# A message-passing kernel on one core: the expansion stage with whole-group edge stores and h2 made on VectorE

## The chip, the cores and the metric

The kernel runs on one core of one Trainium2 chip. The metric is the device time of one execution in microseconds, median of the runs. In the profile the engines are PE (TensorE), DVE (VectorE), ACT (ScalarE), POOL (GpSimd) and SP (SyncE); DMAs are issued from the queues of SP, ACT and POOL.

## What is computed

The reference has 50,000 nodes with 64 features and 50,000 edges, sorted by destination. The first layer normalizes and averages over neighbours three times; the second is an attention layer with a gated update.

```python
h = jnp.maximum(_layernorm(x, axis=-1), 0.0)
x = x + _L0_gnn_ref(h, edge_weight, edge_index)        # three sweeps of x[src]*w summed over dst
h = jnp.maximum(_layernorm(x, axis=-1), 0.0)           # h2 below
x = x + _L1_gnn_ref(h, edge_index, edge_attr_16, ...)
# inside L1, per edge, with src and dst exchanged in role:
feat = jnp.concatenate([x[src], edge_weights, x[dst]], axis=1)
h = jax.nn.relu(feat @ W_att1.T + b_att1)
scores = (h @ W_att2.T + b_att2)[:, 0]                 # softmax over the edges of one src
msg = jax.ops.segment_sum(alpha[:, None] * lin_x[dst], src, num_segments=num_nodes)
# then a GRU step on (x, msg); nodes without edges keep x
```

## The kernel before

Rows come in 392 tiles of 128, and 8 tiles make a group: there are 49 groups (NC), and a group of 64 features is 256 KB. The work falls into these stages: tables and the first normalization (to 280 us), three sweeps (each 392 gathers on POOL, 112 batches of matmuls on PE), the expansion (1875 to 2412 us, with its first rows made from 1853 us), and the attention (to the end).

The change is in the expansion and in the tables that steer it. In it four things run beside each other.

- **h2.** ACT makes the second layer's input h2 = relu(x * scale + shift) for each group, 8 activations of 128x64 (`relu`, L691 to L700), six groups ahead of the edges. DVE adds it to x for the rows of nodes that keep their value (`default_rows`, L1463). SP stores h2 to `t_h2` and the sum to `out` (L495, L497). The buffers H2 and OD have two places each.
- **Edges.** A staircase of 784 steps walks through node tiles and edge tiles at once; 7 steps are a batch, and there are NQ = 112. For each batch SP loads the 7 rows of relative positions to all partitions (`t_rel`, L473) and one group of `t_h2` rows (L484), both in `for_batch`. DVE turns the positions into one-hot matrices (`turned_hots`, L1480; four places in `hotf`). PE multiplies: an opening matmul (L946), 7 matmuls of f32 which show as 14 records (L948), a closing one (L950), at offsets which it reads from the table `steps_t`. The sums stand in the four banks of `acc`.
- **The store of edges.** After each batch ACT copies a bank to one of four places EX (L716) and stores 256 KB to `t_dst` (L720); if the group of edges did not end with this batch, the copy takes a bank that is not used and the store goes to spare rows behind the table (DUMMY). There are 113 copies and 113 stores.
- **Source rows.** POOL gathers the 392 tiles of source rows from `t_xr` into `big` (`gather`, L519, called at L582), 8 for each group, after `n_o` of this group. It waits for nothing else in that loop. Before it stands the wait for the stored rows of `t_xr` (`rows_store`, L461), after it the wait for all edge stores (`ex_s`), then the fix gather and the attention's gathers.

Order is set by hand, in each engine's queue. SP's loop over i stores h2 and out of group i, and then calls `for_batch(i - 3)`, so waits of the one hold up the other. In `for_batch(q)` SP waits until batch q-3 is finished on PE and until load q-1 has landed:

```python
if q >= 3:
    sp.wait_ge(ex_done, q - 2)
if q:
    sp.wait_ge(ex_h[(q - 1) % 4], 16 * ((q - 1) // 4 + 1))
```

A batch that needs only one group of t_h2 rows still issues its load, into an idle place behind the four places of the ring (table entry 14, IDLE). ACT, before the store of batch t, waits for that of t-1:

```python
act.wait_ge(ex_out, t + 4)
if t:
    act.wait_ge(ex_s[(t - 1) % 4], 16 * ((t - 1) // 4 + 1))
```

DVE's queue is `default_rows(0)`, `default_rows(1)`, the last group's second normalization (`second_norm(48)`, L1426 to L1444), and then for each g `default_rows(g)` and `turned_hots(g - 4)`. The sums `partial` (L1408 to L1412) are four operations of 128x512 that DVE runs back to back for each group in the third sweep. The step tables are written by one-partition operations at L1200 to L1223 and in `edge_tables` (L1257 to L1280).

## Time and profile before

| | |
|---|---|
| median of the runs | 3479.58 us |
| runs | 3478.7, 3479.58, 3489.2 us |
| the profiled execution | 3482.05 us, its span 3480.3 us |
| busy: PE, POOL, DVE, ACT | 67%, 67%, 61%, 34% of the span |
| expansion, first half (1883 to 2130 us) | DMA share 1.03, PE busy 156.64 us of 247 |
| expansion, second half (2130 to 2396 us) | DMA share 0.85, PE busy 222.15 us of 266 |

The span is the time from the first to the last record of the execution; a little lies around it. A share of busy time is an average over stages with different limits, so the stage is read by its chain: the work that ended last, followed back from step to step. In brackets behind a row of the timeline stands how long the engine was idle before it and what ended this. "issue" is time in which nothing that the profile shows was waited for. The DMA share is the mean over the 16 DMA engines of the time in which their packets were under way; it can exceed 1 by a little.

### The profile page before, as it was taken

How to read it: one execution, taken by the hardware profiler on the slowest of the kernel's cores; microseconds unless marked ns; L12 is line 12 of the kernel's file. 1: busy time of each engine (PE TensorE's matmuls, PEld its weight loads, DVE VectorE, ACT ScalarE, POOL GpSimd, SP SyncE). 2: the span in 40 equal slices, each digit the busy share in tenths (PEclk: the TensorE clock that was granted, in tenths of full speed). 3: DMA queues.
4: the chain of work that ended last, by engine and by line, in shares of the span. 5: the costliest groups of instructions: out<-in, count | busy, mean ns of one | idle time of the engine just before them, and what ended most of it. 6: DMA issues, size and time to landing. Idle time of an engine off the chain costs nothing.

```text
span 3480.3 us, 54513 instructions
## 1 busy us (share of the span) xinstructions
PE 2326.3 (67%) x11346; PEld 2069.5 (59%) x11347; DVE 2131.5 (61%) x6979; ACT 1192.2 (34%) x4176; POOL 2347.2 (67%) x2372
## 2 busy tenths in 40 slices
PE   3224777776787876677774667886767666666664
PEld 1214777775777775666673556775655555555553
DVE  6997555554555545998784222111777777777776
ACT  7860111111111111111114663112555554555553
POOL 0006777776777766777773777776677777777775
PEclk7555555555555555555555555555887788778777
DMA  7029222221222223774448999886111111111110
GB/s 158 1 76 146 53 50 53 50 53 43 50 53 50 54 56 95 211 211 136 140 143 237 260 260 228 205 211 141 22 25 24 23 24 25 24 24 25 25 23 16
DMA packets 457319, 322.25 MB, mean 93 GB/s; under 512 B 320145, under 2 KB 354446, under 8 KB 457138
## 3 DMA queue, kind: packets, MB, share of 16 engines
q1 hardware_dynamic: 243122, 176.17, 19.0%
q0 software_dynamic: 75328, 76.20, 12.1%
q10 hardware_dynamic: 138688, 68.17, 6.8%
q14 instruction: 154, 1.26, 0.1%
q8 instruction: 27, 0.44, 0.1%
HBM read 191.73 MB, written 136.45 MB: 94 GB/s over the span
## 4 chain that ended last, share of the span: by engine, by line
POOL 38%; issue 21%; DMA 19%; PE 6%; DVE 3%; SPq 2%; ACT 1%; POOLq 1%; ACTq 0%; DVEq 0%
POOL space L519 29%; POOL out_dram L523 9%; DMA space<-t_y,srct_i 7%; DMA space<-t_h 6%; PE psum L900 4%; DMA t_dst<-work 3%; DMA t_dst<-space 3%; PE psum L948 1%; DMA space<-t_dst,lst 1%; SPq L482 1%; DVE scr L1562 1%; SPq L480 1%; PE psum L995 0%; ACT space L782 0%; DVE scr L1553 0%
## 5 line engine op out<-in xcount | busy, mean ns | idle before, releaser
L519 POOL DMA_INDIRECT space<-t_y,srct_i x1176 | 1158.4, 985 | 604.6 <-issue 327.4
L900 PE MATMUL psum<-space 128*128 x4704 | 1089.9, 424 | 0.1
L900 PEld LDWEIGHTS psum<-space 128*128 128x128 f32 x4704 | 1028.8, 330 | 15.6 <-issue 0.2
L1398 DVE TENSOR_SCALAR space<-iota_n,drel,space 128x128 f32<-128x128 f32 x2352 | 643.9, 361 | 527.5 <-PE psum L902 519.0
L674 ACT ACTIVATE space<-psum,space 128x64 f32<-128x64 f32 x1176 | 257.4, 330 | 1360.4 <-PE psum L902 1360.3
L523 POOL DMA_INDIRECT out_dram<-scr,lst x392 | 417.3, 1064 | 139.1 <-issue 118.3
L519 POOL DMA_INDIRECT big<-t_xr,lst x392 | 387.1, 988 | 177.2 <-issue 133.2
L519 POOL DMA_INDIRECT space<-t_dst,lst x392 | 377.1, 962 | 119.5 <-issue 116.1
L948 PE MATMUL psum<-space 128*128 x1568 | 363.3, 425 | 0.0
L948 PEld LDWEIGHTS psum<-space 128*128 128x128 f32 x1568 | 342.8, 330 | 4.9
L976 PE MATMUL psum<-rhs,work 128*128 128x144 f32 x784 | 244.6, 409 | 150.9 <-ACT work L761 150.9
L898 PE MATMUL psum<-zeros_b 128*128 128x64 bf16 x336 | 78.1, 233 | 392.4 <-POOLq L574 224.3
L898 PEld LDWEIGHTS psum<-zeros_b 128*128 128x128 bf16 x336 | 35.2, 105 | 461.5 <-issue 461.5
L976 PEld LDWEIGHTS psum<-rhs,work 128*128 128x128 f32 x784 | 194.0, 294 | 164.7 <-issue 138.2
L995 PE MATMUL psum<-rhs_n,space 128*128 128x320 f32 x784 | 232.0, 446 | 38.5 <-DVE space L1576 19.3
L1576 DVE TENSOR_TENSOR space<-psum,bias_n 128x320 f32<-128x320 f32 x392 | 190.7, 491 | 69.2 <-PE psum L995 54.3
L977 PE MATMUL psum<-rhs_e,work 113*128 113x144 f32 x784 | 228.6, 387 | 0.0
L1480 DVE TENSOR_SCALAR space<-space,node_of 128x896 f32<-128x896 bf16 x112 | 80.1, 715 | 241.2 <-DMA space<-t_rel 240.8
L995 PEld LDWEIGHTS psum<-rhs_n,space 128*128 128x128 f32 x784 | 145.0, 192 | 110.1 <-ACT space L740 32.6
L977 PEld LDWEIGHTS psum<-rhs_e,work 113*128 113x128 f32 x784 | 191.5, 288 | 0.0
L964 PE MATMUL psum<-ident,space 128*128 128x128 f32 x392 | 69.1, 329 | 161.4 <-DMA space<-t_dst,lst 161.4
L964 PEld LDWEIGHTS psum<-ident,space 128*128 128x128 f32 x392 | 52.8, 166 | 188.1 <-issue 176.1
(383 smaller groups left out, 2943.7 us busy)
## 6 DMA issues: line engine op xcount, KB each, us to landing
t_y<-space ACTq DMA_DIRECT2D x147, 256.0 KB, 2.4
space<-t_h SPq DMA_DIRECT2D x113, 256.0 KB, 3.2
work<-t_y SPq DMA_DIRECT2D x98, 256.0 KB
space<-t_rel SPq DMA_DIRECT2D x112, 224.0 KB, 3.9
space<-t_y,srct_i POOLq DMA_INDIRECT x1176, 2.5
t_dst<-space ACTq DMA_DIRECT2D x57, 256.0 KB
t_dst<-work ACTq DMA_DIRECT2D x56, 256.0 KB, 4.0
t_y<-space SPq DMA_DIRECT2D x49, 256.0 KB, 2.1
```

What stands on the lines that cost most here:

```text
L519: pool.indirect_dma_start(out=dst_ap, out_offset=None, in_=table, in_offset=bass.IndirectOffsetOnAxis(ap=idx, axis=0)).then_inc(s, 16)
L523: pool.indirect_dma_start(out=table, out_offset=bass.IndirectOffsetOnAxis(ap=idx, axis=0), in_=src_ap, in_offset=None, bounds_check=bound, ...
L674: S.activation(Y[m][:, i * D:(i + 1) * D], acc[:, (GC * m + i) * D:(GC * m + i + 1) * D], ACT.Copy, scale=scale[:, bass.ds(c, 1)]).then_in ...
L898: T.matmul(acc[:, bass.ds(off[2 * B], D)], zeros_b, zeros_b[:, 0:D], start=True, stop=False)
L900: T.matmul(acc[:, bass.ds(off[B + i], D)], hotf[m][:, i * P:(i + 1) * P], ring_w[:, bass.ds(off[i], D)], start=False, stop=False)
L948: T.matmul(acc[:, bass.ds(off[i], D)], hotf[m][:, i * P:(i + 1) * P], ring_h[:, bass.ds(off[B + i], D)], start=False, stop=False)
L964: mm = T.transpose(psT[i // 4][:, (i % 4) * P:(i % 4 + 1) * P], G4[k][:, i * WG:i * WG + P], ident[:, :])
L976: T.matmul(o, ftS[h][:, i * P:(i + 1) * P], rhs1[:, :], start=True, stop=False)
L977: T.matmul(o, eaT[h][:, :], rhs_e[:, i * H1:(i + 1) * H1], start=False, stop=True).then_inc(at_h, 1)
L995: T.matmul(banks[i % 3][:, 0:5 * D], ftG[k % 2][:, i * P:(i + 1) * P], rhs_n[:, :], start=True, stop=True).then_inc(gr_m, 1)
L1398: v.tensor_scalar(hotf[m][:, i * P:(i + 1) * P], iota_n[:, :], drel[:, c:c + 1], wst[:, c:c + 1], ALU.is_equal, ALU.mult).then_inc(s.hot, 1)
L1576: v.tensor_tensor(gates[k % 2][:, i, :], banks[i % 3][:, 0:5 * D], bias_n[:, :], ALU.add).then_inc(gr_p, 1)
```

## The change

ACT no longer stores after each batch, but once for each whole group of edges: a loop of 49 copies and stores, each of which waits until PE has done the batch that ends the group. The numbers of these batches stand in a third row of counts in `done_t`. A bank is emptied to the place EX of the same number. ACT does not wait for the store before; it waits only until place m is free. PE waits for `ex_out` only as far as the groups that it begins need it (a third value beside `ends`). The spare rows behind `t_dst` are gone.

DVE makes h2 as well (`node_rows`): a product and a sum with broadcast operands, one operation that applies the relu and adds x, and a relu in place. ACT's `relu` is gone.

SP waits for load q-2 in place of q-1, so that two are in flight, and a load that is not needed goes to one of two idle places by the parity of q (table entry 22). PE reads 16 offsets of a batch in one go, not 14. The tables change with it.

```diff
@@ tables
-        t_dst = dram("t_dst", [NP + GC * P, WE])
+        t_dst = dram("t_dst", [NP, WE])
-        ring_h = edge_s[:, 4 * B * P:4 * B * P + IDLE + GW]
+        ring_h = edge_s[:, 4 * B * P:4 * B * P + IDLE + 2 * GW]
@@ SP, for_batch
-                if q:
-                    sp.wait_ge(ex_h[(q - 1) % 4], 16 * ((q - 1) // 4 + 1))
-                else:
+                if q >= 2:
+                    sp.wait_ge(ex_h[(q - 2) % 4], 16 * ((q - 2) // 4 + 1))
+                elif q == 0:
                     sp.wait_ge(ex_h0, 16)
+                    sp.wait_ge(n_x, NC)
-                    sp.wait_ge(n_h, GC * (i + 1))
+                    sp.wait_ge(n_h, i + 1)
@@ POOL, ahead of the attention
-                pool.wait_ge(ex_s[m], 16 * (28 + int(m == 0)))
+                pool.wait_ge(ex_s[m], 16 * (12 + int(m == 0)) + 1)
@@ ACT: relu and store_edges go (L691 to L726); in their place
+            def empty_edges(c, m, w, u):
+
+                act.wait_ge(ex_done, w & 127)
+                act.wait_ge(ex_s[m], 16 * u + 1)
+                S.copy(EX[m], acc[:, GW * m:GW * m + GW]).then_inc(ex_out, 1)
+                act.wait_ge(ex_out, c + 5)
+                act.dma_start(t_dst[bass.ds(c * (GC * P), GC * P), 0:D].rearrange("(t p) f -> p t f", p=P),
+                              EX[m].rearrange("p (t f) -> p t f", f=D)).then_inc(ex_s[m], 16)
+            act.wait_ge(n_x, NC)
+            with act.Fori(0, 12) as t:
...
+                for m in range(4):
+                    empty_edges(4 * t + m, m, ws[m], t)
@@ PE
-                    _, off = nc.values_load_multi_w_load_instructions(steps_t[0:1, bass.ds(ROW * t, 2 * B)], engines=(PEE,),
+                    _, off = nc.values_load_multi_w_load_instructions(steps_t[0:1, bass.ds(ROW * t, 2 * B + 2)], engines=(PEE,),
-                    pe.wait_ge(ex_out, t + 1)
+                    pe.wait_ge(ex_out, ends[2] & 63)
@@ DVE, tables
+            link(v.tensor_copy(st_r[:, :, 20], st_r[:, :, 16]))
+            link(v.tensor_copy(same_i, iota_s[0:1, 0:NQ]))
+            link(v.tensor_scalar(same_i, same_i, 1, 9, ALU.bitwise_and, ALU.logical_shift_left))
+            link(v.tensor_scalar(idle_i, turn_i, -1.0, 1.0, ALU.mult, ALU.add))
+            link(v.tensor_tensor(idle_i, idle_i, same_i, ALU.mult))
+            link(v.tensor_tensor(st_r[:, :, 22], idle_i, st_r[:, :, 2 * B], ALU.add))
+            link(v.tensor_copy(row_t[:, 2 * NQ:3 * NQ], by7(et_row)[:, :, B - 1]))
-            for n in range(2):
+            for n in range(3):
+            link(v.tensor_scalar(done_t[0:1, 2 * P:3 * P], ps[7][0:1, 2 * P:3 * P], 1.0, float(NQ), ALU.add, ALU.min))
@@ DVE, default_rows becomes node_rows
-                dve.wait_ge(n_h, GC * (g + 1))
                 if g >= 2:
+                    dve.wait_ge(n_hs[k], 16 * (g // 2))
                     dve.wait_ge(n_os[k], 16 * (g // 2))
-                v.tensor_tensor(OD[k].rearrange("p (t f) -> p t f", f=D), bigt[:, g * GC:(g + 1) * GC, 0:D],
-                                H2[k].rearrange("p (t f) -> p t f", f=D), ALU.add).then_inc(n_o, 1)
+                link(v.tensor_tensor(h2, x2, bigt[:, a:b, D:D + 1].to_broadcast([P, GC, D]), ALU.mult))
+                link(v.tensor_tensor(h2, h2, bigt[:, a:b, D + 1:W2].to_broadcast([P, GC, D]), ALU.add))
+                v.scalar_tensor_tensor(out=o, in0=h2, scalar=0.0, in1=x2, op0=ALU.max, op1=ALU.add).then_inc(n_o, 1)
+                dve.wait_ge(n_o, g + 1)
+                v.tensor_scalar(H2[k], H2[k], 0.0, None, ALU.max).then_inc(n_h, 1)
```

## Rows read from the trace of the kernel before

**Rows 1.** the profile's page, the chain that ended last, share of the span

```profile
POOL 38%; issue 21%; DMA 19%; PE 6%; DVE 3%; SPq 2%; ACT 1%; POOLq 1%; ACTq 0%; DVEq 0%
```

**Rows 2.** busy us (x instructions), granted PE clock, DMA share, GB/s, by stretch

```profile
1883.00:2130.00 247.00, 156.64 (x728) 145.26 (x729) 60.39 (x89) 145.04 (x389) 185.56 (x185) 0.50 1.03 259
2130.00:2396.00 266.00, 222.15 (x1034) 205.97 (x1033) 46.98 (x65) 37.51 (x64) 195.77 (x202) 0.50 0.85 208
```

**Rows 3.** the chain in order of time in the expansion: start us, length us

```profile
1910.83 4.15 DMA space<-t_h
...
2408.16 2.72 DMA t_dst<-space
```

**Rows 4.** timeline of POOL, end of the expansion: start us, length us

```profile
2394.94 1.06 POOL L519 DMA_INDIRECT big<-t_xr,lst  x1 [0.30 <-issue]
2411.73 0.94 POOL L519 DMA_INDIRECT space<-t_xr,fix_idx  x1 [15.72 <-DMA t_dst<-space]
```

**Rows 5.** the page's costliest groups: busy us, mean ns, idle before and releaser

```profile
L523 POOL DMA_INDIRECT out_dram<-scr,lst x392 | 417.3, 1064 | 139.1 <-issue 118.3
...
L519 POOL DMA_INDIRECT space<-t_dst,lst x392 | 377.1, 962 | 119.5 <-issue 116.1
```

**Rows 6.** timeline of PE, openings of two batches of the third sweep

```profile
1784.53 0.23 PE L898 MATMUL psum<-zeros_b 128*128 128x64 bf16 x1
...
1788.07 0.23 PE L898 MATMUL psum<-zeros_b 128*128 128x64 bf16 x1
```

**Rows 7.** timeline of SP's queue, one step of the first half

```profile
2010.45 0.33 SPq L495 DMA_DIRECT2D t_h<-work  x1
...
2011.60 0.69 SPq L473 DMA_DIRECT2D space<-t_rel  x1
```

**Rows 8.** DMA issues, 1868 to 2130 us: count, KB, median us to landing

```profile
space<-t_h SPq DMA_DIRECT2D x48, 256.0 KB, 4.3
...
space<-t_rel SPq DMA_DIRECT2D x48, 224.0 KB, 5.1
```

**Rows 9.** tile big: duration ns min/median/max, first and last start us

```profile
L519 POOL DMA_INDIRECT big<-t_xr,lst x392: 941/947/1523, 1875.4 to 2394.9; - x196
```

**Rows 10.** timeline of DVE and POOL, a gather that was held

```profile
2011.06 0.68 DVE L1480 TENSOR_SCALAR space<-space,node_of 128x896 f32<-128x896 bf16 x1
...
2011.25 1.31 POOL L519 DMA_INDIRECT big<-t_xr,lst  x1 [0.30 <-issue]
```

**Rows 11.** POOL and DVE, 1875 to 2130 us, then 1350 to 1560 us

```profile
L519 POOL DMA_INDIRECT big<-t_xr,lst x191 | 191.8, 1004 | 107.0 <-issue 63.0 <-DMA t_xr<-big 43.7 <-DVE work L1469 0.3
...
L1469 DVE TENSOR_TENSOR work<-big,work 128x512 f32<-128x512 f32 x45 | 31.2, 694 | 177.5 <-ACT work L699 177.5
...
L519 POOL DMA_INDIRECT space<-t_y,srct_i x154 | 164.3, 1067 | 46.9 <-issue 44.5 <-DMA space<-t_y,srct_i 2.4
...
L1411 DVE SCALAR_TENSOR_TENSOR big<-big,work 128x512 f32<-128x512 f32 x40 | 27.7, 693 | 1.4
```

**Rows 12.** groups by form, whole span, the nearest 128x512 tensor_scalar

```profile
L1299 DVE TENSOR_SCALAR work<-work 128x512 uint32<-128x512 uint32 x16 | 7.0, 440 | 0.0
```

**Rows 13.** timeline, start of the expansion

```profile
1853.50 1.11 DVE L1430 BATCH_NORM_STATS2 tl<-big 128x6 f32<-128x64 f32 x8
...
1858.84 0.69 DVE L1426 TENSOR_TENSOR big<-big,space 128x512 f32<-128x512 f32 x1
...
1866.13 0.38 SPq L461 DMA_DIRECT2D t_xr<-big  x1
...
1875.38 0.95 POOL L519 DMA_INDIRECT big<-t_xr,lst  x1 [43.70 <-DMA t_xr<-big]
```

**Rows 14.** timeline of POOL, two of the three long gaps

```profile
2028.81 0.95 POOL L519 DMA_INDIRECT big<-t_xr,lst  x1 [5.65 <-issue]
...
2328.92 0.95 POOL L519 DMA_INDIRECT big<-t_xr,lst  x1 [4.73 <-issue]
```

**Rows 15.** timeline of DVE, after the step tables

```profile
231.91 0.57 DVE L1227 TENSOR_SCALAR space<-psum 128x392 f32<-128x392 f32 x1 [2.44 <-PE psum L871]
```

More of the change, by code:

```diff
@@ L688, in _ @@
                 empty(48, 0, ws[0], 12)
-            def relu(g):
-                k = g % 2
-                act.wait_ge(n_norm, max(c for c in range(len(LN2) - 1) if LN2[c] <= g) + 1)
-                if g >= 2:
-                    act.wait_ge(n_hs[k], 16 * (g // 2))
-                    act.wait_ge(n_o, g - 1)
-                for i in range(GC):
-                    c = GC * g + i
-                    S.activation(H2[k][:, i * D:(i + 1) * D], bigt[:, c, 0:D], ACT.Relu,
-                                 bias=bigt[:, c, D + 1:D + 2], scale=bigt[:, c, D:D + 1]).then_inc(n_h, 1)
@@ L722, in _ @@
-            for g in range(ACT_LEAD):
-                relu(g)
-            for t in range(NQ + 1):
-                store_edges(t)
-                if t + ACT_LEAD < NC:
-                    relu(t + ACT_LEAD)
+            def empty_edges(c, m, w, u):
[5 more added lines that the diff above has]
+                              EX[m].rearrange("p (t f) -> p t f", f=D)).then_inc(ex_s[m], 16)
@@ new lines, in _ @@
+            for m in range(4):
+                act.sem_inc(ex_s[m], 1)
+            act.wait_ge(n_x, NC)
+            with act.Fori(0, 12) as t:
+                _, ws = nc.values_load_multi_w_load_instructions(done_t[0:1, bass.ds(4 * t + 2 * P, 4)], engines=(ACTE,),
+                                                                 min_val=1, max_val=NQ, skip_runtime_bounds_check_because=COUNTED)
+                for m in range(4):
+                    empty_edges(4 * t + m, m, ws[m], t)
+            act.wait_ge(ex_done, NQ + 1)
@@ L729, in _ @@
+            _, ws = nc.values_load_multi_w_load_instructions(done_t[0:1, 2 * P + 48:2 * P + 49], engines=(ACTE,), min_val=1, max_val=NQ,
+                                                             skip_runtime_bounds_check_because=COUNTED)
+            empty_edges(48, 0, ws[0], 12)
             act.wait_ge(at_d, 1)
@@ L873, in _ @@
             pe.wait_ge(tops_ready, 1)
-            T.matmul(ps[5][:, 0:2 * NQ], ones[0:1, :], row_t, start=True, stop=True).then_inc(tops_used, 1)
+            T.matmul(ps[5][:, 0:3 * NQ], ones[0:1, :], row_t, start=True, stop=True).then_inc(tops_used, 1)
             pe.wait_ge(tops_ready, 2)
-            for k in range(2):
+            for k in range(3):
                 mm = T.transpose(ps[7][0:1, k * P:(k + 1) * P], count[:, k:k + 1], ident[:, :])
@@ L1192, in _ @@
             st_r = steps_t.rearrange("a (q w) -> a q w", w=ROW)
-            last_i, prev_i, turn_i, same_i = [et_i[:, (3 + n) * NQ:(4 + n) * NQ] for n in range(4)]
+            idle_i, last_i, prev_i, turn_i, same_i = [et_i[:, (2 + n) * NQ:(3 + n) * NQ] for n in range(5)]
             def by7(t):
@@ L1275, in edge_tables @@
                     link(v.tensor_scalar(st_r[:, :, 18 + n], same_i, float(IDLE), None, ALU.add))
-                link(v.tensor_scalar(turn_2, turn_i, float(IDLE - NOTHING), float(NOTHING - IDLE), ALU.mult, ALU.add))
-                link(v.tensor_tensor(st_r[:, :, 22], st_r[:, :, 19], turn_2, ALU.add))
-                link(v.tensor_scalar(same_i, prev_i, -float(NC), float(GC * P), ALU.add, ALU.mult))
-                link(v.tensor_tensor(same_i, same_i, turn_i, ALU.mult))
-                link(v.tensor_scalar(st_r[:, :, 20], same_i, float(DUMMY), None, ALU.add))
             cur = [0]
@@ L1482, in _ @@
             for g in range(2):
-                default_rows(g)
+                node_rows(g)
             second_norm(NC - 1)
             for g in range(2, NC):
-                default_rows(g)
+                node_rows(g)
                 if g > EX_LAG:
```

46 lines of the change are left out of this document (13 added, 33 removed).

## The prediction

> **What bounds the kernel now.** I read the profile in this order: the chain that ended last, then the stage in which the edited lines run (busy time by stretch), then the chain and the timeline at that stage's end and start, then the groups of instructions there.
>
> The chain is 38% POOL and 19% DMA [rows 1]: the kernel is paced by the GpSimd queue, which issues some 2,350 indirect DMAs of about 1.25 us each. The change touches one stage, the expansion, from 1875 us to 2412 us, and there the chain leaves POOL. In it PE turns t_h2 rows into one row for each edge, batch by batch (112 batches), while POOL gathers the source rows into `big` (392 gathers). The stretches in [rows 2] show two halves. Up to about 2130 us the DMA engines are full (share 1.03) and PE is idle 37% of the time; there the chain is made of loads of t_h, 4.15 us for the one shown (48 such pieces) [rows 3], because SP lets only one be in flight. From 2197 us it is made of stores to t_dst of 2.7 to 4.6 us, one for each batch (53 pieces), because ACT waits for store t-1 before it issues store t. The last lands at 2408.16 + 2.72 = 2410.88 us [rows 3].
>
> The other strand of that stage decides what the edit is worth. POOL's 392 gathers run from 1875.4 to 2394.94 + 1.06 = 2396.00 us; POOL is then idle for 15.72 us, until the last edge store lands, and begins the attention stage at 2411.73 [rows 4]. The attention is POOL's again: 392 gathers of 962 ns and 392 scatters of 1064 ns, each followed by 0.3 us of issue, with only 139.1 - 118.3 = 20.8 us of other waiting in the scatters [rows 5]. So the end moves with the time at which POOL can begin it, and **an edge strand that ends earlier gains at most 15.4 us** (15.72 less the 0.3 of issue that stays) as long as the gathers end where they do.
>
> **The edge strand after the change.** It needs to end before 2396 us, 15 us earlier, and the parts give more. (1) Stores: 49 groups instead of 113, and ACT no longer waits for the previous store. In the second half the batch then costs what PE needs: consecutive batches of the third sweep, same matmuls, start 1788.07 - 1784.53 = 3.54 us apart [rows 6]. I take 3.65. Before it was about 266/64 = 4.16 us, 64 being the batches in that stretch (1034 of 16 records each) [rows 2]. (2) Two loads in flight in place of one. A load of 4.3 us and SP's issues no longer set the first half. (3) DVE makes h2 in four operations. That makes a new loop: the hots of a batch wait for its t_rel load, the next h2 stands behind them in DVE's queue, and SP waits for that h2 before it issues the next t_rel load. Its length for two steps is 1.15 us from SP's h store to its t_rel issue [rows 7], 5.1 us for the load to land [rows 8], 0.7 us for the hots, about 2.65 us for h2: 9.6 us, 4.8 us a step. The DMA load gives about the same: a t_dst store of 256 KB for 0.44 of the steps instead of for each takes 0.14 MB off some 1.4 MB (259 GB/s in 5.4 us), 4.8 us. So 4.8 us in place of 5.4.
> The strand starts as before, at about 1883 us: 46 steps of 4.8 and 67 of 3.65 end at 1883 + 221 + 245 = 2349 us, 2353 with the store. With no gain at all in the first half it would be about 2380. **Both are before the gathers end**, so the 58 us that the strand gains are mostly slack, and what is late next is POOL.
>
> **What it does to POOL.** Three terms.
> (a) The idle 15.4 us go.
> (b) DVE gets more to do beside the gathers, and that costs them time. An undisturbed gather takes 947 ns [rows 9]. The timeline shows a hold: a gather takes 1.31 us, 0.36 more, when the hots operation starts 0.19 us before it [rows 10]. The mean makes it a price: with one tensor_tensor and one hots operation in each step, 191 gathers take 1004 ns, 191 x 0.057 = 10.9 us over some 49 groups, 0.22 a group; in the third sweep, where DVE runs four 0.69 us operations back to back for each of 40 groups, 154 gathers take 1067 ns, 154 x 0.120 = 18.5 us, 0.46 a group [rows 11]. The new h2 is such a chain: two tensor_tensor and one scalar_tensor_tensor at 0.69 us and one tensor_scalar over 128x512, for which the nearest row has 0.44 us [rows 12]; 2.51 us in place of 2.76, so 0.46 x 2.51/2.76 = 0.42. Extra: 0.42 - 0.22 = 0.20 us a group, **49 x 0.20 = 9.8 us**. The bounds: 0, if the chain meets the gathers in their insensitive middle, and 49 x (0.72 - 0.22) = 24.5 us, if each group holds two gathers by the 0.36 us of [rows 10]. It can't be under 0, as no DVE operation on these tiles is taken away. I take 9.8, as the sweep's rows are the same pattern. The hots operations stay at 112.
> (c) The start. After the last normalization SP stores the rows on which the gathers wait: last y4 sum at 1858.84, store issued at 1866.13, first gather 1875.38 [rows 13]. DVE is idle before 1858.84, waiting for ACT's relu; now it fills this with two h2 groups, from 1853.50 + 1.11 = 1854.6 on: 2 x 2.65 us end at 1859.9, 1.1 us later. Against that, h2 stores 2 and 3, which now follow the store of the rows at once, come some 3 us after it, and its 9.2 us to landing shrink by about that 1.1 us. I take 0, with bounds of -1 and +1.1.
> The three stalls of 4.7 to 5.7 us in the gathers, about every 118 of them (two are shown) [rows 14], are left as they are: no event of the trace ends them. Their bound is -15 us if they come from the DMA load, 0 if not; I take 0, since the second and third come at share 0.85 and are as regular as the first.
>
> A rule of the Trainium skill speaks against this edit (page "SBUF — State Buffer", section "Who interferes with whom"): a DVE operation with two SBUF inputs contends with a GpSimd operation that reads SBUF, a tensor_scalar in its two-port mode with any, and the loser waits for the whole instruction. ScalarE, from which the work is taken, is not part of that contention by the page. The held gather of [rows 10] agrees; taken literally, for every gather that a chain meets, it would put the sum near the upper end above, some 15 us over my figure; the means of [rows 11] speak for much less.
>
> **Covered parts.** The seven small DVE operations added to the step tables (about 0.27 us each, 1.9 us) stand before a wait of 2.44 us for PE [rows 15], so nothing; without the cover 1.9 us. The third count (about 0.7 us) stands before the first sweep's tables, which POOL reads only at its fourth group, while PE's first batch needs eight landed gathers first: nothing. PE reads 16 offsets instead of 14 and three ends instead of two in a sequencer that runs ahead: 0. Idle loads going to two places is what lets two be in flight. ACT's waits for n_x and for ex_done hold only its own queue, in which the relu no longer stands; attention on ACT begins with source rows that need the last gather to land.
>
> **The sum.** POOL's last gather ends at 2396.0 + 9.8 = 2405.8; 0.3 of issue, attention from 2406.1 instead of 2411.73: -5.6 us. The profiled execution took 3482.05 us (span 3480.3), so 3476.4; the median shown, 3479.58, is 2.5 lower, giving **3474.0 us**. The runs of before lie within 3478.7 to 3489.2, and 0.3%, 10.4 us, is what a measurement of this kernel can tell from no change.
>
> **Rivals.**
> 1. The stalls of the gathers go too, as SP and ACT move less: 15.4 idle + 14 of stalls - 9.8 = -20 us, 3460 us. For: none is seen in the emptier sweeps and attention. Against: their even spacing. Chance 0.12.
> 2. The edge strand still ends last (the new loop on DVE is longer than 4.8 us, or PE waits for ACT to free a bank): a first half of 6.0 us a step (2159 us) and a second of 3.8 gives 2414 + 3, about +3 us against now, 3483 us. Against: both would have to be worse than the rows say. Chance 0.06. Or the edit does not do what it says and the order of loads stays as it is, but h2 on DVE costs: no change, 3480 us. Chance 0.04.
> 3. Slower: a gather that meets DVE's chain waits for all four operations, as the gaps between them are only 0.03 us. A chain of 2.6 us then costs 1.3 us a group on average, 49 x (1.3 - 0.22) = 53 us, less 15.4: +37 us, 3517 us. It turns the gain into a loss from 0.31 us extra a group, and passes 0.3% from 0.53. Against: 0.46 in all in the sweep. Chance 0.06.
>
> **How the numbers follow.** The forecast case (POOL bounds the stage, extra hold 0 to 24.5 us) has 0.72. Its own range is 3474.0 - 9.8 - 1 = 3463 to 3474.0 + 14.7 + 1.1 = 3490. I cut the high end, reached only at twice the hold of the sweep's rows, to 3485, and extend the low end to 3459 for the first rival. Faster by over 0.3% (below 3469): rival 1 with 0.12 and the lower part of the forecast case, extra hold under 5 us, 0.12, so 0.24. Slower by over 0.3% (over 3490): 0.06 and a sliver, 0.07. Within: 0.69.
>
> **What would show it.** In the profile after: no idle time of POOL before the fix gather beyond 0.3 us, and first attention gather near 2406 us (if it still waits for a t_dst store, rival 2); the last edge store near 2353 us; gather mean in the first half about 1.05 us against 1.004 (at 1.2 or more, rival 3); PE batches 3.6 to 3.8 us apart in the second half and about 4.8 in the first; first source gather within 1 us of 1875.4; three stalls (fewer, rival 1). The prediction fails if the extra hold is far from 0.2 us a group, as everything else on POOL's path is taken as it stands.

## The result, and the profile of the changed kernel

| | before | after |
|---|---|---|
| median of the runs | 3481.53 us (3474.79 to 3494.43, 6 runs) | 3461.80 us (3459.78 to 3463.31, 6 runs) |
| profiled execution, its span | 3482.05, 3480.3 us | 3462.72, 3460.9 us |

The ratio is 0.9933, with a 95% interval of 0.9916 to 0.9951: the kernel is 0.67% faster. The forecast was 3474.0 us, so "within 0.3%" was the case I held likeliest, and it is not what happened. The time lies inside the range, 12 us below the forecast.

The span is 19.4 us shorter. This section splits it for this one pair of executions; the next one says how far each part repeats. From the page of after, the chain and the groups of POOL (busy us, mean ns, idle before and releaser), against [rows 1] and [rows 5]:

```profile
POOL 39%; issue 21%; PE 12%; DMA 11%; DVE 5%; SPq 1%; ACT 1%; POOLq 1%; DVEq 0%; ACTq 0%
...
L521 POOL DMA_INDIRECT out_dram<-scr,lst x392 | 411.5, 1050 | 140.2 <-issue 118.2
L517 POOL DMA_INDIRECT big<-t_xr,lst x392 | 390.4, 996 | 177.2 <-issue 132.4
L517 POOL DMA_INDIRECT space<-t_dst,lst x392 | 376.5, 960 | 119.5 <-issue 119.5
```

The same group of the source gathers on the page of the kernel before:

```profile
L519 POOL DMA_INDIRECT big<-t_xr,lst x392 | 387.1, 988 | 177.2 <-issue 133.2
```

The timeline of after at the points of [rows 13], [rows 14] and [rows 4], with the last edge store:

```profile
1857.78 0.68 DVE L1408 TENSOR_TENSOR big<-big,space 128x512 f32<-128x512 f32 x1
...
1865.07 0.38 SPq L458 DMA_DIRECT2D t_xr<-big  x1
...
2028.27 0.94 POOL L517 DMA_INDIRECT big<-t_xr,lst  x1 [4.39 <-issue]
...
2387.98 0.40 ACTq L694 DMA_DIRECT2D t_dst<-space  x1
...
2390.78 0.19 DVE L1484 MEMSET work<- 128x1 f32 x2 [14.20 <-DMA t_dst<-space]
...
2396.42 0.94 POOL L517 DMA_INDIRECT big<-t_xr,lst  x1 [0.30 <-issue]
2397.66 0.94 POOL L517 DMA_INDIRECT space<-t_xr,fix_idx  x1 [0.30 <-issue]
```

What the reader is to see:

- **The turn.** POOL's idle before the fix gather is 0.30 us, not 15.72. The attention begins at 2397.66 and not at 2411.73, 14.07 us earlier.
- **The start.** The last rows' normalization begins 1.1 us earlier (1857.78 against 1858.84), and so does the first gather (the tile's first start, below).
- **The hold.** 392 gathers are busy for 390.4 us in place of 387.1: +3.3 us in this pair. Two further profiles of the kernel before, below, show 390.4 as well.
- **The stalls.** All three are still there: 4.39, 4.46 and 5.49 us, 0.9 us less in sum than before (5.65, 4.83, 4.73). In both kernels they come after 113, 226 and 339 gathers, so every 113 gathers, and not every 118 as the prediction has it.

So -1.1 + 3.3 - 0.9 - 15.4 = -14.1 us, which is the shift of the attention's start. The remaining 5.4 us come after it: from the fix gather to the end of the span it took 1068.6 us before and 1063.2 now. The scatters (L521) are 5.8 us less busy.

```profile
L517 POOL DMA_INDIRECT big<-t_xr,lst x392: 938/945/1402, 1874.3 to 2396.4; - x196
```

That is tile `big` of after (duration min/median/max in ns, first and last start), against [rows 9]. The edge strand (the work from the loads of t_h2 rows to the stores of edges), in busy us (x instructions) by stretch, in the columns of [rows 2]:

```profile
1883.00:2130.00 247.00, 177.57 (x827) 164.64 (x826) 141.58 (x226) 12.88 (x22) 186.77 (x185) 0.50 0.96 248
2130.00:2396.00 266.00, 206.64 (x961) 191.68 (x961) 41.08 (x63) 15.81 (x27) 195.70 (x201) 0.50 0.61 159
```

PE is 21 us busier in the first stretch, and 15 us less busy in the second, where it has fewer batches left. In the second DMA fell from 0.85 to 0.61, and yet PE is idle for 59 us of it, 9 of them behind its last batch. How its batches begin shows the group of PE's opening matmuls, 2105 to 2385 us, idle time before them and what ended it, first before, then after:

```profile
L946 PE MATMUL psum<-zeros_b 128*128 128x64 bf16 x67 | 15.5, 232 | 53.4 <-issue 20.6 <-ACT work L716 12.4 <-DMA space<-t_h 11.3
```

```profile
L927 PE MATMUL psum<-zeros_b 128*128 128x64 bf16 x65 | 15.1, 232 | 56.1 <-issue 48.5 <-DVE space L1467 3.2 <-ACT work L692 2.2
```

The waits for ACT and for loads went, as they should; the pauses did not get shorter. They are now "issue", time in which PE waited for nothing in the profile.

### The profile page after: what moved, and what is told of

Its sections match the earlier page's. It is cut to its first block, busy times and chain, and to the rows that moved or that the text cites. A ratio compares the mean times of both kernels' runs of the same rounds, so it can differ in the third digit from the quotient of the medians.

```text
span 3460.9 us, 53808 instructions
## 1 busy us (share of the span) xinstructions
PE 2327.8 (67%) x11347; PEld 2071.7 (60%) x11348; DVE 2213.7 (64%) x7131; ACT 1018.3 (29%) x3720; POOL 2342.2 (68%) x2372
## 4 chain that ended last, share of the span: by engine, by line
POOL 39%; issue 21%; PE 12%; DMA 11%; DVE 5%; SPq 1%; ACT 1%; POOLq 1%; DVEq 0%; ACTq 0%
POOL space L517 27%; POOL out_dram L521 11%; DMA space<-t_y,srct_i 6%; PE psum L929 5%; PE psum L881 5%; DMA space<-t_rel 4%; DVE space L1380 1%; DVE tl L1412 1%; DVE work L1454 0%; DVE work L1455 0%; DVE work L1453 0%; PE psum L927 0%; PE psum L976 0%; DVE big L1408 0%; PE psum L879 0%
## 5 line engine op out<-in xcount | busy, mean ns | idle before, releaser
L517 POOL DMA_INDIRECT big<-t_xr,lst x392 | 390.4, 996 | 177.2 <-issue 132.4
L521 POOL DMA_INDIRECT out_dram<-scr,lst x392 | 411.5, 1050 | 140.2 <-issue 118.2
L879 PE MATMUL psum<-zeros_b 128*128 128x64 bf16 x336 | 78.2, 233 | 390.6 <-POOLq L572 215.3
L1467 DVE TENSOR_SCALAR space<-space,node_of 128x896 f32<-128x896 bf16 x112 | 79.3, 708 | 309.0 <-DMA space<-t_rel 307.7
```

What stands on the lines that cost most here:

```text
L517: pool.indirect_dma_start(out=dst_ap, out_offset=None, in_=table, in_offset=bass.IndirectOffsetOnAxis(ap=idx, axis=0)).then_inc(s, 16)
L521: pool.indirect_dma_start(out=table, out_offset=bass.IndirectOffsetOnAxis(ap=idx, axis=0), in_=src_ap, in_offset=None, bounds_check=bound, ...
L879: T.matmul(acc[:, bass.ds(off[2 * B], D)], zeros_b, zeros_b[:, 0:D], start=True, stop=False)
```

## The experiments

Times are given against the kernel before on the same chip. "Edge store" is the time at which ACT issues the last one; "turn" is POOL's idle ahead of the fix gather; "pace" is the mean distance of the t_rel loads 45 to 111 on SP's queue, 66 batches; "attention" is the span from the fix gather on. All from the profiled execution of each.

| kernel | median, ratio (95%) | first, last gather's end | edge store | turn | pace | attention |
|---|---|---|---|---|---|---|
| before | 3481.53 | 1875.4, 2396.0 | 2408.2 | 15.72 | 4.09 | 1068.6 |
| after | 3461.80, 0.9933 (0.9916 to 0.9951) | 1874.3, 2397.4 | 2388.0 | 0.30 | 4.21 | 1063.2 |
| after, again | 3467.53, 0.9949 (0.9929 to 0.9969) | 1878.0, 2401.6 | 2391.6 | 0.30 | 4.22 | 1064.5 |
| h2_on_act | 3468.41, 0.9952 (0.9933 to 0.9971) | 1878.4, 2395.7 | 2386.2 | 0.30 | 4.11 | 1070.0 |
| long_relu | 3470.50, 0.9955 (0.9936 to 0.9974) | 1875.4, 2403.0 | 2389.8 | 0.30 | 4.20 | 1064.3 |
| h2_only | 3472.01, 0.9963 (0.9950 to 0.9975) | 1875.8, 2398.8 | 2398.1 | 2.89 | 4.11 | 1067.9 |
| one_load | 3469.05, 0.9951 (0.9938 to 0.9964) | 1873.9, 2395.5 | 2389.5 | 0.30 | 4.19 | 1064.9 |
| stores_alone | 3466.10, 0.9953 (0.9937 to 0.9970) | 1875.0, 2395.4 | 2389.1 | 0.30 | 4.08 | 1069.2 |
| pool_lands | 3464.38, 0.9934 (0.9912 to 0.9957) | 1879.8, 2389.1 | 2393.4 | 7.87 | 4.20 | 1067.2 |
| offsets14 | 3476.36, 0.9976 (0.9964 to 0.9987) | 1876.6, 2400.2 | 2405.2 | 8.60 | 4.40 | 1067.1 |
| ends4 | 3478.07, 0.9979 (0.9968 to 0.9990) | 1878.6, 2400.2 | 2406.3 | 9.72 | 4.39 | 1067.3 |
| lands_ends4 | 3477.61, 0.9975 (0.9962 to 0.9987) | 1875.3, 2383.1 | 2403.1 | 23.58 | 4.39 | 1067.6 |
| packed16_2 | 3462.72, 0.9941 (0.9927 to 0.9954) | 1875.5, 2396.1 | 2382.2 | 0.30 | 4.11 | 1064.5 |
| lands_packed | 3452.50, 0.9909 (0.9894 to 0.9924) | 1875.8, 2384.7 | 2382.0 | 1.08 | 4.11 | 1065.0 |

The changed kernel taken again beside the last two gave 3467.04 us (0.9952, 0.9938 to 0.9965). The kernel before, profiled twice more (executions of 3490.9 and 3490.5 us), had a turn of 17.69 and 18.75 us, an attention of 1067.9 us both times, and the first gather at 1879.6 and 1878.8. So the start of the expansion wanders by some 4 us between executions of one kernel, more than the 1.1 us that I read from one pair, and differences of under about 4 us between two spans are not read here unless a term inside the stage shows them.

The busy time of the gathers wanders too. The second profile of the kernel before has this line, and the third 390.4 us as well, against 387.1 us in the first:

```profile
L519 POOL DMA_INDIRECT big<-t_xr,lst x392 | 390.4, 996 | 177.6 <-issue 133.2
```

The changed kernel has 390.4, 390.4 and 390.7 us in its three profiles. So what the change adds to the gathers lies between 0 and 3.6 us, and the +3.3 us of the first pair is near its upper end. The attention is 5.4 us shorter in the first pair and 3.3 to 3.4 us by the other profiles (1067.9 against 1064.5 and 1064.6).

**The price of h2 on VectorE: h2_on_act.** The changed kernel with h2 back on ACT, ahead of the edge copies by six groups, and with one DVE addition a group as before. ACT's loop over the groups is written out for this.

```diff
-                link(v.tensor_tensor(h2, x2, bigt[:, a:b, D:D + 1].to_broadcast([P, GC, D]), ALU.mult))
-                link(v.tensor_tensor(h2, h2, bigt[:, a:b, D + 1:W2].to_broadcast([P, GC, D]), ALU.add))
-                v.scalar_tensor_tensor(out=o, in0=h2, scalar=0.0, in1=x2, op0=ALU.max, op1=ALU.add).then_inc(n_o, 1)
-                v.tensor_scalar(H2[k], H2[k], 0.0, None, ALU.max).then_inc(n_h, 1)
+                v.tensor_tensor(OD[k].rearrange("p (t f) -> p t f", f=D), bigt[:, g * GC:(g + 1) * GC, 0:D],
+                                H2[k].rearrange("p (t f) -> p t f", f=D), ALU.add).then_inc(n_o, 1)
@@ ACT, in the loop of the edge copies
+                    relu_to(16 * (4 * t + m + 1) // 7 + 6)
```

> The changed kernel with h2 back on ACT: 8 relu activations a group, placed in ACT's queue ahead of the stores by batch number, DVE adds x only. Stores of whole groups and two loads in flight stay. The prediction's step (three more DVE operations a group cost the gathers 0.20 us a group, 9.8 us) expects the source gathers to end some 10 us earlier, near 2387, and the kernel near 3452. The rival reading of the two profiles (the added operations cost 3 us in all, since a held gather falls into step with the chain) expects them to end 1 to 4 us earlier, near 2394. In both cases the edge strand must not end later than that; its first half then lacks the DVE loop and lasts 4.7 us a step or less by the one, as the DMA load sets it, or 4.8 again by the other.

Its page has for the gathers, against 390.4 to 390.7 us in the executions of the changed kernel:

```profile
L517 POOL DMA_INDIRECT big<-t_xr,lst x392 | 386.7, 987 | 174.2 <-issue 130.3
```

So three operations more in each of 49 groups cost the gathers 3.7 us by this comparison, 0.08 us a group and not 0.20. It is the largest figure that the pairs give: stores_alone (387.6 us, h2 on ACT) against one_load (389.9, h2 on DVE) gives 2.3 us, and the kernel before (387.1, 390.4, 390.4) against h2_only (390.6) 0.2 to 3.5. The price is 0 to 0.08 us a group; that it is far from 0.20 is clear of the noise, its own size is not. The attention takes the saving back: with h2 on ACT it is the longest of all, 1070.0 us. In sum there is no difference in time.

**Why so little: long_relu.** The timeline of POOL and DVE in the changed kernel shows how a gather is held. Start and length in us:

```profile
1897.54 0.69 DVE L1455 SCALAR_TENSOR_TENSOR work<-work,big 128x512 f32<-128x512 f32 x1
1897.89 1.15 POOL L517 DMA_INDIRECT big<-t_xr,lst  x1 [0.30 <-issue]
1898.26 0.43 DVE L1457 TENSOR_SCALAR work<-work 128x512 f32<-128x512 f32 x1
1899.07 0.69 DVE L1467 TENSOR_SCALAR space<-space,node_of 128x896 f32<-128x896 bf16 x1 [0.37 <-DMA space<-t_rel]
1899.35 1.22 POOL L517 DMA_INDIRECT big<-t_xr,lst  x1 [0.30 <-issue]
1899.67 0.69 DVE L1453 TENSOR_TENSOR work<-big 128x512 f32<-128x512 f32 x1
1900.39 0.69 DVE L1454 TENSOR_TENSOR work<-work,big 128x512 f32<-128x512 f32 x1
1900.87 1.02 POOL L517 DMA_INDIRECT big<-t_xr,lst  x1 [0.30 <-issue]
1901.11 0.69 DVE L1455 SCALAR_TENSOR_TENSOR work<-work,big 128x512 f32<-128x512 f32 x1
1901.84 0.43 DVE L1457 TENSOR_SCALAR work<-work 128x512 f32<-128x512 f32 x1
1902.20 0.94 POOL L517 DMA_INDIRECT big<-t_xr,lst  x1 [0.30 <-issue]
```

Take the first gather. At its start L1455 has 1898.23 - 1897.89 = 0.34 us to go, and the gather takes 0.21 us over its 0.94. The others: 0.41 to go, +0.28; 0.21 to go, +0.08; 0.07 to go, nothing. Each time it is what is left of that one operation, less about 0.12 us. The operations that follow in the same gather cost nothing, although the chain runs on. And the gathers fall in step with the chain. An undisturbed gather with its pause takes 1.25 us; a held one ends so that the next gather starts 1.13 us (1.25 - 0.12) after the end of the operation that held it, whatever was left of that one. L1454 ends at 1901.08 and the next gather starts 1.12 us later; by then L1455 is over, and L1457, being of 0.43 us, has 0.07 us left, less than the 0.12 that cost nothing. In the whole expansion 29 gathers start under L1457, with 0.05 to 0.07 us of it left, and none is held.

A tensor_scalar holds at a second place too. In the same view L1467 starts 0.36 us after a gather, with no operation under the gather's start, and it takes 0.22 us over:

```profile
1913.85 1.16 POOL L517 DMA_INDIRECT big<-t_xr,lst  x1 [0.30 <-issue]
1914.21 0.69 DVE L1467 TENSOR_SCALAR space<-space,node_of 128x896 f32<-128x896 bf16 x1 [1.54 <-DMA space<-t_rel]
```

If the short last operation is what keeps the price down, the same relu as a 0.69 us operation must cost, as some 0.33 us of it is then left:

```diff
-                v.tensor_scalar(H2[k], H2[k], 0.0, None, ALU.max).then_inc(n_h, 1)
+                v.scalar_tensor_tensor(out=H2[k], in0=H2[k], scalar=0.0, in1=H2[k], op0=ALU.max, op1=ALU.max).then_inc(n_h, 1)
```

> The changed kernel with the last of the four h2 operations, the relu in place (0.43 us, ends before the gather behind it needs anything), made a scalar_tensor_tensor with two tile inputs (0.69 us), same result. If gathers fall into step with the chain, this operation now reaches into the start of a gather in most groups, 0.2 us each: the sum of gather times in the expansion rises from 390 us by 6 to 10 us and the attention starts as much later. If the price goes by the length of the chain alone, as the prediction had it (0.46 us for 2.76 us of operations), it rises by 49 x 0.04 = 2 us.

```profile
L517 POOL DMA_INDIRECT big<-t_xr,lst x392 | 396.9, 1012 | 175.4 <-issue 130.7
```

The gathers take 6.5 us more than in the changed kernel, for 49 x 0.26 = 12.7 us of DVE time. The timeline of long_relu has the same chain as above, up to its last operation:

```profile
1898.64 0.69 DVE L1454 TENSOR_TENSOR work<-work,big 128x512 f32<-128x512 f32 x1
1899.12 1.02 POOL L517 DMA_INDIRECT big<-t_xr,lst  x1 [0.30 <-issue]
1900.09 0.69 DVE L1457 SCALAR_TENSOR_TENSOR work<-work 128x512 f32<-128x512 f32 x1
1900.45 1.15 POOL L517 DMA_INDIRECT big<-t_xr,lst  x1 [0.30 <-issue]
```

The gather at 1900.45 has 0.33 us of L1457 to wait out and takes 0.21 us over its 0.94. Of the 22 gathers that start under L1457 in this kernel, all but one are held by some 0.2 us: 4.4 us of the 6.5. The edit changes the kind of the operation as well as its length, but a tensor_scalar under a gather's start holds it in the same way (L1467 above, 0.41 to go, +0.28), so it is the length that counts. 0.26 us of DVE time more in each group costs 0.13 us here; the chain in place of the one addition, 2.50 - 0.69 = 1.81 us more, had cost 0.08 at most. So the price of this chain lies in where its last operation ends against the gathers, and not in its length.

**Which part ends the wait at the turn: h2_only, stores_alone, one_load.** The kernel before with h2 on DVE and nothing else (ACT's part of the edit; DVE and SP change as in the diff above):

```diff
@@ ACT, the loop of copies and stores
-            for g in range(ACT_LEAD):
-                relu(g)
+            act.wait_ge(n_x, NC)
             for t in range(NQ + 1):
                 store_edges(t)
-                if t + ACT_LEAD < NC:
-                    relu(t + ACT_LEAD)
```

> The kernel before with h2 on DVE alone: 113 copies and stores on ACT, one load in flight, as before. The edge strand's second half keeps its chain of stores, 4.17 us a batch; the last edge store lands at 2411 or, if the new loop on DVE (t_rel load, hots, next h2, next t_rel load; 4.8 us a step) is hidden behind the 5.4 us of the load chain, within 3 us of that. POOL idles before the attention as before, less what the added DVE operations cost its gathers (3 us by the profile after, 10 us by the prediction), which is hidden here. Time as before, 3478 to 3484 us. If ACT's relu between copies and stores was what slowed the stores of the first half, the strand ends up to 10 us earlier.

The edge store is issued 10 us earlier (2398.1), at the same pace in the second half (4.11 and 4.09): all of it comes in the first half, where ACT's eight activations a group no longer stand between its copies. That they are the cause is argued; no run takes them away and nothing else. 2.89 us of the turn stay.

The other parts alone, whole-group stores with h2 on ACT and one load in flight (h2_on_act together with the edit below):

> Stores of whole groups alone: h2 stays on ACT and one load of t_h2 rows is in flight, as in the kernel before. If the fewer stores carry the gain (one load in flight cost nothing beside them), the strand ends near 2390, POOL's gathers end last at about 2396, and the time is that of the changed kernel with h2 on ACT, 3464 to 3469 us. If it takes two of the three parts, the strand ends later than the gathers and the time lies between 3469 and 3480 us.

The edge store comes at 2389.1, 19 us earlier, and the turn is 0.30. So either part alone brings most of the gain: 0.9963 and 0.9953 against 0.9933 to 0.9952 for all of it. What the strand gains beyond the end of the gathers is slack. The gain of the strand lies in the first half alone: in the second the pace is 4.09 us a batch before and 4.21 after.

The changed kernel with one load in flight:

```diff
-                if q >= 2:
-                    sp.wait_ge(ex_h[(q - 2) % 4], 16 * ((q - 2) // 4 + 1))
-                elif q == 0:
+                if q >= 1:
+                    sp.wait_ge(ex_h[(q - 1) % 4], 16 * ((q - 1) // 4 + 1))
+                else:
```

> The changed kernel with one load of t_h2 rows in flight again (SP waits for load q-1). The first half goes back to at least the 5.4 us a step of load latency and issues, now with the new loop on DVE beside it: 46 x 0.6 = 28 us later, so the last edge store lands near 2391 + 28 = 2419 and the attention begins there: +21 us, 3483 us, the whole gain gone. If the two loads were not what shortened the first half but the fewer stores, the strand still ends before the gathers (2397) and the time stays within 3 us of the changed kernel.

Edge store 2389.5 against 2388.0, the same time: two loads in flight and the second idle place bring nothing beside the DVE chain, as the loop over t_rel, DVE and SP sets the pace there. The chain of waits of the changed kernel has 21 loads of t_rel between 1883.11 and 2073.30 us, one every 9.5 us (two steps), where that of before had loads of t_h [rows 3]. With h2 on ACT, where this loop does not exist, the second load does help: from the first gather to t_rel load 45 it is 220.7 us in h2_on_act and 229.2 in stores_alone. It is slack there too.

**The pace of the second half: offsets14, ends4, packed16_2.** The pauses of PE are "issue", time for which the profile shows no wait. What PE's sequencer does between two batches is to read the offsets from the step table, 16 and 3 values now, 14 and 2 before. Three sizes more:

```diff
@@ offsets14: 14 + 3
-                    _, off = nc.values_load_multi_w_load_instructions(steps_t[0:1, bass.ds(ROW * t, 2 * B + 2)], engines=(PEE,),
+                    _, off = nc.values_load_multi_w_load_instructions(steps_t[0:1, bass.ds(ROW * t, 2 * B)], engines=(PEE,),
@@ ends4: 16 + 4
-                    _, ends = nc.values_load_multi_w_load_instructions(steps_t[0:1, bass.ds(ROW * t + 18, 3)], engines=(PEE,),
+                    _, ends = nc.values_load_multi_w_load_instructions(steps_t[0:1, bass.ds(ROW * t + 18, 4)], engines=(PEE,),
@@ packed16_2: 16 + 2, the third value in the low bits of the second
+                link(v.tensor_scalar(same_i, same_i, float(IDLE), None, ALU.add))
+                link(v.tensor_tensor(st_r[:, :, 19], same_i, st_r[:, :, 20], ALU.add))
-                    pe.wait_ge(ex_out, ends[2] & 63)
+                    pe.wait_ge(ex_out, ends[1] & 63)
-                    T.matmul(acc[:, bass.ds(ends[1], D)], zeros_b, zeros_b[:, 0:D], start=False, stop=True).then_inc(ex_done, 1)
+                    T.matmul(acc[:, bass.ds(ends[1] & 3584, D)], zeros_b, zeros_b[:, 0:D], start=False, stop=True).then_inc(ex_done, 1)
```

> The changed kernel with 14 offsets read by PE in one go instead of 16. The second half of the edge strand runs at 4.45 us a batch where the prediction had 3.65, with gaps of 0.35 to 1.8 us ahead of a batch whose loads and hots landed long before. If PE's sequencer reading its table sets these gaps, they change with the number read (14 is one more instruction of reading, so longer gaps by some tenths of a us, strand end 10 to 20 us later, and POOL would wait for it: up to +10 us). If not, nothing moves: 3459 to 3464 us.

> The changed kernel with PE reading four values in its second table read, not three (the fourth is not used). The smallest gap ahead of a batch is 0.25 us with reads of 14 and 2 values, 0.34 with 16 and 3, 0.56 with 14 and 3, so the read sizes stand on PE's path. If odd sizes are what costs, 16 and 4 gives a smallest gap of 0.1 to 0.25 and the strand ends 5 to 15 us earlier than 2391; the time does not move, as POOL's gathers end last (3460 to 3468 us). If only the number of values counts, the gap grows to about 0.45 and the strand ends 7 us later, at POOL's end or just behind it.

> The changed kernel, but PE's third end value is packed into the second (low six bits), so PE reads 16 + 2 values for a batch and not 16 + 3, and masks one more. Theory A (the reads of PE's sequencer set the shortest pause ahead of a batch, and the pair 16 + 2 is the one of the sweeps, whose batches are 3.54 us apart): shortest pause about 0.25 us and not 0.34, second half of the edge strand about 6 us shorter (66 batches), last edge store issued about 6 us earlier. Theory B (each register operation counts as much as a read): shortest pause 0.34 us or more, nothing gained. Under both POOL's gathers end the expansion, so the time is that of the changed kernel within 2 us.

The shortest pauses ahead of a batch, in the timelines of PE, are 0.23 us before (14 + 2), 0.34 after (16 + 3), 0.21 for 16 + 2, and 0.56 for 14 + 3 and for 16 + 4. One row each of packed16_2 and of offsets14:

```profile
2193.03 0.23 PE L927 MATMUL psum<-zeros_b 128*128 128x64 bf16 x1 [0.21 <-issue]
```

```profile
2194.17 0.23 PE L927 MATMUL psum<-zeros_b 128*128 128x64 bf16 x1 [0.57 <-issue]
```

So the reads are on the strand's path. Neither case expected for ends4 came: its pause is as long as that of offsets14. With 14 + 3 and 16 + 4 the shortest pause is 0.22 us longer, 14.5 us in 66 batches, and the edge store comes 14 to 15 us later, counted from the first gather (528.6 and 527.7 us behind it, against 513.7). That is past the gathers, and the turn opens again, by 8.60 and 9.72 us. The diff's "16 offsets, not 14" is therefore no detail: without it the ratio is 0.9976, with it 0.9933 to 0.9952, 8 us or more. It is not the number of values alone that counts, as 17 cost more than 19. What else does was not tried.

**The stalls: pool_lands, lands_ends4, lands_packed.** POOL waits, before each group, for the landing of the group two before:

```diff
                 pool.wait_ge(n_o, g + 1)
+                if g > 1:
+                    m = (g - 2) % 4
+                    pool.wait_ge(SW[0].g[m], 16 * GC * (12 + int(m == 0) + (g - 2) // 4 + 1))
                 pool.sem_inc(order, 1)
                 for c in range(g * GC, (g + 1) * GC):
-                    gather(bigt[:, c, :], t_xr, srcs_i[:, c:c + 1], NP - 1, xs_g)
+                    gather(bigt[:, c, :], t_xr, srcs_i[:, c:c + 1], NP - 1, SW[0].g[g % 4])
@@ ACT, ahead of the attention
-            act.wait_ge(xs_g, 16 * J)
+            for m in range(4):
+                act.wait_ge(SW[0].g[m], 16 * GC * 2 * (12 + int(m == 0)))
```

> The changed kernel, with one wait added on POOL ahead of each group of source gathers: until the gathers of the group before last have landed. The three stalls of 4.4 to 5.7 us, 118 gathers apart, show only in this stage, the only one in which POOL issues gathers without ever waiting for some to land. If that is their cause, they go (-14 us on POOL, last gather near 2383), the edge strand, which lands at 2391, is then last, and the time falls by 6 to 7 us to about 3455. If the stalls come from the DMA load or from something at a fixed number of gathers, they stay, and the wait costs 0 to 5 us.

Tile `big` of this kernel, what its engine was idle for:

```profile
  issue: 108.6, 356
  DMA t_xr<-big: 44.6, 1
  DMA big<-t_xr,lst: 10.7, 35
```

No pause of a gather is over 0.5 us; the three stalls of 13 to 15 us in sum are gone. The 35 pauses that end with a landing are 10.7 us for 35, just the 0.30 us that each gather has anyway. From first to last the gathers take 509.3 us, against 523.1. lands_ends4 and lands_packed have none either (507.8 and 508.9 us); all kernels without the wait have three. So the stalls come from gathers issued without ever waiting for a landing, and not from the load on the DMA engines, which is as high here (share 0.66 in 2130 to 2370 us, 0.63 in the changed kernel). One rival is left: the edit also spreads the landings over four semaphores where there was one, and four without the wait were not tried. The time cannot be told from the changed kernel's (0.9934), and the end of POOL says why:

```profile
2388.20 0.94 POOL L517 DMA_INDIRECT big<-t_xr,lst  x1 [0.30 <-issue]
2397.01 0.94 POOL L517 DMA_INDIRECT space<-t_xr,fix_idx  x1 [7.87 <-DMA t_dst<-space]
```

The edge strand is late again. The expectation of the next run was written before the result of ends4, when the read of four values could still have been the quicker one:

> POOL's wait for landed gathers (no stalls) together with the read of four values. With the wait alone the gathers ended at 2389.1 and POOL then idled 7.9 us for the last edge store. If the read of four shortens the strand by 5 us or more, POOL starts the attention at about 2389 to 2391 (measured from a first gather at 1879.8) with no idle time, 7 us earlier than with the wait alone: 3455 to 3459 us. If it does not, 3464 as with the wait alone.

The turn is 23.58 us, and the time is that of ends4 alone (0.9975 and 0.9979). Where the edge strand ends last the stalls cost nothing. The opposite pairing has the quicker reads and the wait of POOL:

> The two together: POOL waits before each group of gathers for the landing of the group two before, and PE reads 16 + 2 values. POOL's wait takes the three stalls away (about 14 us of gathers), which with reads of 16 + 3 was given back as 7.9 us of waiting for the last edge store. Theory A: the edge strand ends 6 us earlier, POOL waits some 2 us before the fix gather, and the kernel is about 5 us faster than the changed one (ratio to it 0.9985). Theory B: as with the wait alone, no difference to the changed kernel.

```profile
2383.77 0.94 POOL L517 DMA_INDIRECT big<-t_xr,lst  x1 [0.30 <-issue]
2385.79 0.94 POOL L517 DMA_INDIRECT space<-t_xr,fix_idx  x1 [1.08 <-DMA t_dst<-space]
```

3452.50 us, 14.5 us less than the changed kernel on the same chip (3467.04), and 0.9909 of the kernel before. packed16_2 alone gave 3462.72 beside it, and its edge store is 7 us earlier in vain, since the gathers end at 2396.1. POOL now waits 1.08 us at the turn, so both strands end within 1 us of each other. This version is faster than both kernels.

## Why the prediction was right and where it was wrong

- **Right: the bound and the turn.** POOL's wait at the turn was what the edge strand could give. It gave 15.4 us, and 0.30 us of issue is left in every kernel whose strand ends ahead of the gathers. In the two further profiles of the kernel before the turn was 17.69 and 18.75 us, so 15.4 is the low end of what there was to gain.
- **Right: the first half.** 4.8 us a step were forecast from the loop over t_rel's load, the hots, h2 and SP; the t_rel loads 3 to 46 are 4.78 us apart on average.
- **Right: the stalls stay.** They do. Of their cause the forecast had only the doubt; with the wait for landings they are gone. Its spacing of 118 gathers was misread, it is 113.
- **Wrong: term (b), the hold, mis-sized.** Forecast 0.20 us a group, 9.8 us; measured 3.3 us between the two kernels and 3.7 with h2_on_act, and 0 to 3.6 us over all profiles of the two kernels. The step that failed is "as the sweep's rows are the same pattern": the sweep's four operations are all of 0.69 us, and the chain ends with one of 0.43. long_relu, whose four are all of 0.69, takes 6.5 to 9.8 us over the kernel before (396.9 against 390.4 and 387.1), where the sweep's price without the scaling gives 49 x (0.46 - 0.22) = 11.8. So the sweep's mean comes nearer for a chain like the sweep's, and is still too high. The bound of 0 was named for a chain that meets the gathers where they are insensitive, and that was the nearer end. This is 6.5 us of the miss in the pair, and more by the other profiles.
- **Wrong: the attention "as it stands".** It is 5.4 us shorter in the pair and 3.3 to 3.4 by the other profiles, and the forecast had no term for it. The rows that hold a scatter are those of two DVE operations (L1583 and L1592 before, L1570 and L1579 after). In the kernel before one of them was under the start of 84 scatters, after of 74. Over the 1.0 us of the others these scatters take 26.0 us longer before and 20.0 after: 6.0 us, which accounts for the 5.8 us of the scatters. With h2 on ACT 84 to 91 scatters take over 1.2 us (five executions), with h2 on DVE 69 to 81 (twelve), and the scatters are busy for 417.3 to 418.3 us against 411.4 to 414.9. That goes with where h2 is made in all 17. The length of the stage does not go with it alone: with h2 on DVE it is 1063.2 to 1065.0 us in the seven executions in which POOL waits 1.08 us or less at the turn, and 1067.1 to 1067.9 in the five in which it waits longer, within 1.5 us of the kernel before. How a stage that is over by then shifts the phase of the next was not settled.
- **Wrong, without price: the edge strand's second half.** 3.65 us a batch was forecast from the sweep; it is 4.21, and the last edge store lands at about 2391 us, 38 us later than forecast. The step "PE reads 16 offsets instead of 14 and three ends instead of two in a sequencer that runs ahead: 0" failed: the reads are in PE's pause. The third end costs 0.10 us a batch and 7 us of the 38, as packed16_2 shows; the two unlucky sizes cost 0.22 us a batch more. The larger part of the 38 us is that a batch of this stage did not come down to the sweep's 3.54 us, and of this the cause stays open: the mean pause is 0.74 us where the shortest is 0.21 (packed16_2). The strand's spare time was 7 us and not 43. That the forecast of the turn came true with so little to spare is in part luck.
- **Small.** The start gained 1.1 us, the end of the bounds (but see how it wanders), and the stalls 0.9.

The sum of the forecast was -5.6 us; 6.5 + 5.4 + 1.1 + 0.9 us less makes -19.5, against -19.4 measured. That it closes is no evidence of its own, as these are the parts of one pair; by the other profiles the hold costs 3 us less, the attention gives 2 us less, and the turn gives 2 to 3 us more.

The rule from the Trainium skill ("SBUF — State Buffer", section "Who interferes with whom"), that the loser waits for the whole instruction, fits each held gather: it waits for the rest of one operation. As a price for a chain it does not hold here, as only an operation that is under one of two short places of the gather counts; the median gather is undisturbed at 0.945 us. The section also says that a tensor_tensor takes only the read side of the shared ports and that making descriptors needs the write side, which it calls inferred; the rows agree: L1467 at 0.36 to 1.05 us of the gather at 1913.85 costs it 0.22 us, L1453 at 0.32 to 1.01 us of that at 1899.35 nothing beyond what the operation under its start explains.

**Rivals.** The first (stalls gone, 3460 us) gives nearly the measured time for a reason that the trace refutes: they are all there. The second (edge strand last) is what offsets14 and ends4 show, at 3476 to 3478 us; it was 7 us away, and given 0.06; how near it was the forecast did not see. The third (a gather waits for the whole chain, +37 us) is refuted by the rows above.

## What to carry to other kernels

Where two strands meet, cost both to their ends: the gain is that of the later one up to the end of the other, and an experiment that shortens only the one that is not last shows nothing until it is paired. The price of VectorE work beside GpSimd's gathers is not read from its busy time but from what is under the gather's start, and in this kernel a short last operation was worth more than a short chain. One profile of each kernel is not enough for a term of 3 us: the busy time of the same 392 gathers was 387.1 and 390.4 us in executions of one kernel. Reads of a table by a sequencer belong in the sum of a loop whose body is a few microseconds long.

## What was not expected of the hardware

- Gathers issued back to back with no wait for a landing stall for 3.4 to 6.5 us after every 113 of them, in all 14 profiles without the wait. The edit with a wait for landings that are long past takes the stalls away and costs nothing (392 gathers in 509.3 us in place of 523.1).
- PE's reads of 14 + 2, 16 + 2, 16 + 3, 14 + 3 and 16 + 4 values from SBUF leave shortest pauses of 0.23, 0.21, 0.34, 0.56 and 0.56 us between batches.
- The hold goes both ways. L1467, at 1905.20 and 0.50 us into a gather, took 0.89 us in place of 0.69, and the gather its 0.95:

```profile
1904.70 0.95 POOL L517 DMA_INDIRECT big<-t_xr,lst  x1 [0.30 <-issue]
1905.20 0.89 DVE L1467 TENSOR_SCALAR space<-space,node_of 128x896 f32<-128x896 bf16 x1 [2.94 <-DMA space<-t_rel]
```
